# First attention's scores as plain float32 products on 32 columns of the array for each sequence

### What does this kernel compute?

```python
q = apply_rope(q, positions, D, THETA)
k = apply_rope(k, positions, D, THETA)
qg = q.reshape(B, Tt, HKV, G, D)
scale = 1.0 / np.sqrt(D)
logits = jnp.einsum('bqhgd,bkhd->bhgqk', qg, k) * scale
logits = jnp.where(mask, logits, jnp.finfo(logits.dtype).min)
p = jax.nn.softmax(logits, axis=-1)
```

### Which lines change?

Before, `scores` made 12 rounded matmuls per step, each on 128 keys and 512 query columns. Now it makes 16 plain float32 matmuls, one for each sequence of the chunk: 32 key columns as weights, 128 query columns (4 heads of 32 tokens), written to the 32 partitions of that sequence in one bank. VectorE writes the rotated queries and keys as float32 into `q_f` and `k_f` (keys in two buffers), and the splits by ScalarE and GpSimd, five each per step, are gone. The four copies of ScalarE into `sT` are gone too: VectorE's transpose reads the bank.

```diff
-            q_hi, q_lo = (sb(n, [P, GROUP, CT], F32R, first) for n in ("q_hi", "q_lo"))
+            q_f = sb("q_f", [P, GROUP, CT], of=first)
-            k_hi, k_lo = (sb(n, [P, CT], F32R, first) for n in ("k_hi", "k_lo"))
+            k_f = [sb(f"k_f{i}", [P, CT], of=first) for i in range(2)]
...
             def scores(s):
-                pe.wait_ge(qk_ok, s * 5 + 5)
+
+                pe.wait_ge(roped, s * 5 + 5)
                 for t in range(TILES):
-                    ins = three(att[:, t, :], (k_hi[:, tile(t)], k_lo[:, tile(t)]),
-                                (q_hi[:, :, tile(t)], q_lo[:, :, tile(t)]), True, True)
+                    for b in range(4):
+                        mine = slice(t * P + b * T, t * P + b * T + T)
+                        ins = nc.tensor.matmul(att[quarter(b), 0, tile(t)], k_f[s % 2][:, mine], q_f[:, :, mine],
+                                               start=True, stop=True)
                 ins.then_inc(s_full, 1)

             def values(s):
                 pe.wait_ge(p_ok, s + 1)
-                pe.wait_ge(s_evac, s * 4 + 4)
+                pe.wait_ge(s_evac, s + 1)
...
-            def qk_out(which, s, dst):
-                at = rope_at(which, s)
-                act.wait_ge(rope_sum, at + 1)
-                copy(dst, r_cos[:, at % 2, :]).then_inc(qk_hi_ok, 1)
-
...
-            def scores_out(s):
-                act.wait_ge(s_full, s + 1)
-                if s:
-                    act.wait_ge(sT_free, s)
-                for b in range(4):
-                    src = att[quarter(b), :, :].rearrange("p a (g t) -> p a g t", g=GROUP)
-                    copy(sT[quarter(b), :, :].rearrange("p (a g) t -> p a g t", a=TILES), src[:, :, :, quarter(b)])\
-                        .then_inc(s_evac, 1)
...
             def rope(which, s):
...
                 if at >= 2:
-                    dve.wait_ge(qk_ok, at - 1)
+                    dve.wait_ge(roped, at - 1)
...
-                tt(r_cos[:, half, :], r_cos[:, half, :], r_sin[:, half, :], ALU.add).then_inc(rope_sum, 1)
+                dst = k_f[s % 2][:, :] if which == "k" else q_f[:, int(which[1]), :]
+                tt(dst, r_cos[:, half, :], r_sin[:, half, :], ALU.add).then_inc(roped, 1)
...
             def softmax_first(s):
-                dve.wait_ge(s_evac, s * 4 + 4)
-                nc.vector.transpose(sc[:, :, :], sT[:, :, :]).then_inc(sT_free, 1)
-                dve.wait_ge(sT_free, s + 1)
+                dve.wait_ge(s_full, s + 1)
+                turned = att[:, 0, :].rearrange("p (a t) -> p a t", t=T)
+                nc.vector.transpose(sc[:, :, :], turned).then_inc(s_evac, 1)
+                dve.wait_ge(s_evac, s + 1)
...
-            def qk_lo(which, s, dst, hi):
-                at = rope_at(which, s)
-                pool.wait_ge(qk_hi_ok, at + 1)
-                lo(dst, r_cos[:, at % 2, :], hi).then_inc(qk_ok, 1)
```

More of the change, by code:

```diff
@@ L256, in build @@
             own = sb("own", [P, CHUNKS, CT], U8, first)
-            k_hi, k_lo = (sb(n, [P, CT], F32R, first) for n in ("k_hi", "k_lo"))
+            k_f = [sb(f"k_f{i}", [P, CT], of=first) for i in range(2)]
             p_hi, p_lo = (sb(n, [P, TILES * GROUP, T], F32R, first) for n in ("p_hi", "p_lo"))
-            sT, sc, pT = (sb(n, [P, TILES * GROUP, T], of=first) for n in ("sT", "sc", "pT"))
+            sc, pT = (sb(n, [P, TILES * GROUP, T], of=first) for n in ("sc", "pT"))
             mask_u = sb("mask_u", [P, CHUNKS * TILES, T], U8, first)
@@ L295, in build @@
         ha_hi_ok, ha_ok, ho_f_ok, ho_hi_ok, ho_ok = sems("ha_hi_ok ha_ok ho_f_ok ho_hi_ok ho_ok")
-        rope_part, rope_sum, qk_hi_ok, qk_ok, v_hi_ok = sems("rope_part rope_sum qk_hi_ok qk_ok v_hi_ok")
-        s_full, s_evac, sT_free, sub_ok, exp_ok, pT_ok, p_hi_ok, p_ok, softening = sems(
-            "s_full s_evac sT_free sub_ok exp_ok pT_ok p_hi_ok p_ok softening")
+        rope_part, roped, v_hi_ok = sems("rope_part roped v_hi_ok")
+        s_full, s_evac, sub_ok, exp_ok, pT_ok, p_hi_ok, p_ok, softening = sems(
+            "s_full s_evac sub_ok exp_ok pT_ok p_hi_ok p_ok softening")
         pv_full, o_hi_ok, o_ok = sems("pv_full o_hi_ok o_ok")
@@ L822, in step @@
                 ends = k == KVH - 1 and c < CHUNKS - 1
-                qk_out("k", s, k_hi[:, :])
                 refill("k", s)
-                if k == 0 and c:
-                    pass
                 values_f("v", s)
                 refill("v", s)
-                qk_out("q0", s, q_hi[:, 0, :])
                 refill("q0", s)
-                qk_out("q1", s, q_hi[:, 1, :])
                 if s:
@@ L834, in step @@
                 refill("q1", s)
-                qk_out("q2", s, q_hi[:, 2, :])
                 refill("q2", s)
-                qk_out("q3", s, q_hi[:, 3, :])
                 out = full(("vT", s))
@@ L849, in step @@
                         hidden_a(i, c + 1)
-                scores_out(s)
                 exponent(s, sc[:, :, :], HD ** -0.5)
@@ L998, in _ @@
                     refill("b3", c - 1)
-            act.wait_ge(qk_ok, STEPS * 5)
+            act.wait_ge(roped, STEPS * 5)
             keys_out(0)
@@ L1372, in _ @@
                 step(s)
-            dve.wait_ge(qk_ok, STEPS * 5)
+            dve.wait_ge(roped, STEPS * 5)
             keys_lo(0)
@@ L1442, in step @@
                 ends = k == KVH - 1 and c < CHUNKS - 1
-                qk_lo("k", s, k_lo[:, :], k_hi[:, :])
                 refill("k", s)
@@ L1446, in step @@
                 for g in range(GROUP):
-                    qk_lo(f"q{g}", s, q_lo[:, g, :], q_hi[:, g, :])
                     refill(f"q{g}", s)
@@ L1522, in _ @@
                 step(s)
+            pool.wait_ge(roped, STEPS * 5)
             for x in (*v2_hi, *v2_lo):
```

### What did one profiled run look like?

The page is one execution under the profiler, slowest core; times in us unless marked ns, Lnnn a source line. Parts: engine busy times, 40 slices in busy tenths (PEclk is TensorE's granted clock), DMA queues, the critical chain, the costliest instruction groups (busy, mean ns, idle before and its releaser), DMA issues.

```text
span 1915.9 us, 29807 instructions
## 1 busy us (share of the span) xinstructions
PE 1805.2 (94%) x11680; PEld 1489.1 (78%) x11680; DVE 1262.1 (66%) x1886; ACT 852.8 (45%) x1480; POOL 1056.2 (55%) x760
## 2 busy tenths in 40 slices
PE   6689999999999999999999999999878989899887
PEld 5568888878888887888888788887767778788776
DVE  4897767677767767767767767776455755564632
ACT  4335443434444343444444344434456656465521
POOL 6456565656565566566566566655444546436340
PEclk9899999999999999999999999999877989989989
DMA  5222332332333233233232333322322122223211
GB/s 174 61 71 87 93 94 83 89 101 85 91 98 90 74 92 103 87 100 93 82 90 83 99 103 89 87 86 78 94 66 66 55 84 66 94 66 90 97 42 44
DMA packets 77754, 164.11 MB, mean 86 GB/s; under 512 B 8880, under 2 KB 9136, under 8 KB 76720
## 3 DMA queue, kind: packets, MB, share of 16 engines
q1 hardware_dynamic: 77616, 162.21, 28.5%
HBM read 153.78 MB, written 8.39 MB: 85 GB/s over the span
## 4 chain that ended last, share of the span: by engine, by line
PE 77%; DVE 10%; POOL 4%; ACT 3%; issue 3%; DMA 2%; POOLq 0%; SPq 0%; DVEq 0%; ACTq 0%
PE ring L435 22%; PE ring L436 22%; PE ring L437 22%; PE att L507 2%; POOL w_lo L1407 2%; PE ring L584 2%; PE att L572 2%; PE att L435 2%; PE ring L472 2%; PE att L437 2%; PE att L436 1%; DMA raw<-in_stream 1%; ACT sT L728 1%; POOL act_lo L1407 1%; DVE sc L1155 1%
## 5 line engine op out<-in xcount | busy, mean ns | idle before, releaser
L1407 POOL TENSOR_TENSOR w_lo<-raw,w_hi 128x512 fp32r<-128x512 f32 (+1 forms) x472 | 696.4, 1489 | 364.0 <-ACT w_hi L728 363.7
L435 PE MATMUL ring<-act_hi,w_hi 128*128 128x512 f32 x1200 | 483.6, 403 | 25.6 <-POOL w_lo L1407 15.5
L436 PE MATMUL ring<-act_hi,w_lo 128*128 128x512 f32 x1200 | 476.4, 397 | 0.0
L437 PE MATMUL ring<-act_lo,w_hi 128*128 128x512 f32 x1200 | 474.8, 396 | 0.0
L728 ACT ACTIVATE w_hi<-raw 128x512 fp32r<-128x512 f32 (+1 forms) x472 | 308.4, 677 | 103.7 <-DMA raw<-in_stream 63.4
L1407 POOL TENSOR_TENSOR q_lo<-roping,q_hi 128x512 fp32r<-128x512 f32 x128 | 165.9, 1296 | 243.1 <-ACT q_hi L728 243.1
L435 PEld LDWEIGHTS ring<-act_hi,w_hi 128*128 128x128 f32 x1200 | 231.7, 193 | 78.4 <-issue 16.3
L435 PE MATMUL ring<-o_hi,w_hi 128*128 128x512 f32 x704 | 277.8, 395 | 11.0 <-DVE o_lo L1109 8.7
L436 PE MATMUL ring<-o_hi,w_lo 128*128 128x512 f32 x704 | 275.6, 391 | 0.0
L437 PE MATMUL ring<-o_lo,w_hi 128*128 128x512 f32 x704 | 275.5, 391 | 0.0
L728 ACT ACTIVATE q_hi<-roping 128x512 fp32r<-128x512 f32 x128 | 80.9, 632 | 425.3 <-DVE roping L1104 425.3
(11 more groups left out here) (125 smaller groups left out, 2638.4 us busy)
## 6 DMA issues: line engine op xcount, KB each, us to landing
raw<-in_stream SPq DMA_DIRECT2D x232, 320.0 KB, 2.9
raw<-in_stream SPq DMA_DIRECT2D x240, 256.0 KB, 2.7
raw<-in_xT SPq DMA_DIRECT2D x16, 256.0 KB, 2.7
y_T<-y_acc SPq DMA_DIRECT2D x4, 1024.0 KB, 4.9
raw<-y_T SPq DMA_DIRECT2D x16, 256.0 KB, 3.1
x<-in_xT SPq DMA_DIRECT2D x16, 256.0 KB, 3.8
out_T<-x SPq DMA_DIRECT2D x3, 1024.0 KB, 6.3
out_T<-x SPq DMA_DIRECT2D x4, 256.0 KB, 2.1
```

Of the source, the lines that this page charges most:

```text
L435: nc.tensor.matmul(out, w[0], x[0], start=start, stop=False)
L436: nc.tensor.matmul(out, w[1], x[0], start=False, stop=False)
L437: return nc.tensor.matmul(out, w[0], x[1], start=False, stop=stop)
L1407: return nc.gpsimd.tensor_tensor(out, whole, f(hi), ALU.subtract)
```

### How fast was the old version?

| what | before |
|---|---|
| time, median of 3 (lowest to highest) | 1921.55 us (1920.84 to 1922.42) |
| the profiled execution's own time; its span | 1917.7 us; 1915.9 us |
| granted TensorE clock, mean of the span | 0.957 |
| busy: TensorE matmuls, weight loads | 1805.2 us (94%), 1489.1 us (78%) |
| busy: VectorE, ScalarE, GpSimd | 1262.1 us (66%), 852.8 us (45%), 1056.2 us (55%) |
| share of the chain that ended last: TensorE, VectorE, GpSimd, ScalarE | 77%, 10%, 4%, 3% |

### What was predicted before the run?

The prediction took TensorE to bound the first attention: 32 x 1.5 = 48 us less, with 3 us from the other engines 51, of which it counted on 46, giving 1876 us in a range from 1860 to 1950.

### Faster or slower?

Change in run time: -3.1%.

| what | before | after |
|---|---|---|
| time, median of 4 (lowest to highest) | 1921.99 us (1920.84 to 1923.27) | 1861.45 us (1860.51 to 1863.28) |
| ratio, 95% interval | | 0.9687 (0.9672 to 0.9703) |
| the profiled execution's own time; its span | 1917.7 us; 1915.9 us | 1861.65 us; 1859.9 us |
| granted TensorE clock, mean of the span | 0.957 | 0.954 |

The change took 60.5 us off, 3.1%. The profiled execution of before, at 1917.7 us, was quicker than the four that the table counts, so the two spans differ by 56.0 us only. The page of the kernel after: span, busy time with its share of the span and the number of instructions, and the shares of the chain that ended last.

The account below looks back on a forecast made before the run.

Parts of the forecast that it names:

- The bound: First attention, 32 steps, 60 to 1340 us: TensorE sets the pace, busy 1259.87 of 1280 us; only its work counts.
- The price of the scores: TensorE, each step of the first attention: 16 plain float32 matmuls take 1.25 us in place of 2.77 us.
- four passes: Scores on TensorE: one plain float32 product estimated as four passes of 128 columns, 0.23 us in all.
- four groups divide them by four: Scores on TensorE: if four column groups work at once, 16 x 0.23 / 4 = 0.92 us per step.
- entering and leaving the tiled form: TensorE, around a step's scores: about 0.3 us, read from the full matmul behind the values, 0.42 against 0.23 us.
- The rival: Scores: column groups share one operand stream and run in turn, 4.0 us per step, about 1961 us; slower given 0.25.
- the relief of the other engines: First attention: ScalarE roundings and copies and GpSimd subtractions removed, off the path, 3 us allowed of TensorE's 20 us idle.
- A window that starts at 60 us: The span 60 to 1340 us of the first attention, from which the prediction read the engines' busy times.
- its own sum of 51: Whole kernel: 48 us from TensorE's 32 steps, with the 3 us from the other engines 51 us less.
- a discount of 5 us: Whole kernel: of the 51 us summed, the prediction counted on only 46.

### Why was the prediction right?

**What decided.** The change makes the scores of a step as 16 plain float32 products, one for each sequence, each on a quarter of the array's columns (a column group), in place of 12 rounded matmuls on the whole array. The time went from 1922.0 to 1861.5 us because TensorE, which sets the pace of the first attention, needs 1.21 us in place of 2.77 us for a step's scores, and it needs so little because four column groups of the array work at the same time. With all 16 products put on one group a step's scores took 3.61 us and the kernel 1938.3 us, slower than before the change. With the same products issued group by group they took 2.39 us (1901.8 us), and as the change issues them, with neighbours on different groups, 1.01 us; there four matmuls start within 0.02 us.

**The bound was named rightly.** The prediction said that only what TensorE does counts between 60 and 1340 us. With the scores made twice, the second set cost 0.87 us per step on TensorE and the kernel lost 25.6 us, nearly the 27.8 us that this makes in 32 steps. And with all the removed work of ScalarE and GpSimd put back, a regular step took 37.61 us, exactly as without it.

**The price of the scores was right.** It was put together from two estimates: that a plain float32 product takes four passes, and that four groups divide them by four, 0.92 us, with 0.3 us for entering and leaving the tiled form. The prediction wrote 1.25 us for the sum; its two terms make 1.22 us, and 1.21 us were measured. Plain float32 on the whole array took 3.45 us for the four products of a step, which makes sixteen passes of 0.215 us. A second set of the same 16 products right behind the first added 0.87 us, a quarter of 3.45; a set by itself took 1.01 us, and the full matmul behind it 0.2 us more than its neighbours, so the form cost 0.34 us where 0.3 were allowed. Only 0.19 of these 0.3 us had been read from a row (0.42 in place of 0.23 us); that the rest came out is partly luck. The step became 1.52 us shorter, against the 1.5 us that the prediction went on with: 48.6 us in 32 steps against 48. The Trainium skill, in "FP8 and Floating Point Precision", section "TensorE Precision Notes", says that true FP32 goes through the array in four passes, one for each pair of high and low parts; the trace agrees, in that a product of 512 columns cost 0.86 us (two matmuls of 0.43 us), 3.7 times the 0.23 us of a rounded one. The Trainium skill, in "TensorEngine Tiling (Array Packing)", section "Key Properties", says that different tiles can load weights and multiply in parallel; 1.01 us against 3.61 us agrees.

**The rival did not come.** The strongest way to slower was that the column groups take one stream in turn, 4.0 us per step and 1961 us. Its price was nearly right: forced onto one group, the scores took 3.61 us and 0.2 us more behind them, and the kernel took 1938.3 us, in which the relief of the other engines is contained. Its condition did not hold.

**The term that was mis-sized** is the relief of the other engines, "off the path", for which 3 us were allowed. It returned about 10: with the splits and copies put back the kernel took 1871.8 us, 10.4 us more (its four runs spread over 6 us, so this is known to a few us only). In the steady steps they are off the path indeed. But at the start TensorE waited until GpSimd had subtracted the first keys and queries, in a queue that also held weights: the first scores came at 59.2 us before the change, at 51.7 us after it, and at 58.2 us with the work put back. At each change of chunk the work cost 1.1 us more, and in the last step 1.4 us. At a change of chunk TensorE waits for VectorE's chain, and two of its operations took 1.03 us longer while GpSimd was subtracting. A window that starts at 60 us cannot show the wait at the start. The prediction also counted on 46 us of its own sum of 51, a discount of 5 us in the wrong direction; with the sum kept and 10 us for the other engines the forecast would have been 1863 us in place of 1876. So the measured 1861.5 us lies in the range of 1860 to 1950, but only 1.5 us above its lower end.

**What stays open.** The spans of the two profiled executions differ by 56.0 us, the medians by 60.5; the profiled execution of before was 4 us quicker than the median, and its second attention was 3.3 us shorter than in the one after. No run explains these few microseconds. Nor did any run make the rounded products in the 32-column form, so it is not shown that the form needs plain float32 to gain as much.

### What carries over to other kernels?

When only small diagonal blocks of a product are wanted, compute these alone on column groups of the array, and issue neighbours on different groups: the order of the same 16 products was worth 1.38 us per step here, and one group for all of them lost the whole gain. Plain float32 operands save other engines the splitting but cost TensorE more than three rounded matmuls of the same shape (3.45 against 2.77 us), so they pay where the form wins it back. And work that is off the path in the steady state can be on it at the start and at every change of stage: read the windows there too before calling its removal free.

### What did the runs show of the hardware that was not expected?

A plain float32 product stands in the trace as two weight loads and two matmuls, 1024 for 512 products; on the whole array each of 512 columns holds TensorE for 0.43 us, against 0.23 us for a rounded one. VectorE was slower beside GpSimd in one kind of operation and not in another. In the run with the splits put back, VectorE's last addition of the rotation, which reads both operands from the on-chip memory, took 0.69 to 0.70 us in the 62 cases in which GpSimd had no instruction at the time, and up to 2.12 us in the 98 others. The multiplication by the cosines that goes ahead of it, which reads one operand from the accumulator banks, took 0.68 to 0.69 us in all 160 cases, 119 of them beside GpSimd. What the two engines compete for no run shows. VectorE's transpose took as long from the accumulator bank (709 ns) as from the buffer before (711 ns).
